# One transfer in place of two for the first slot of a three-slot ring, in a weighted-mean kernel

## The diff under test

The transfers of 2 and 5 chunks into slot 0 are replaced by one of 7, like that of every other slot. A partition then gets rows 7p to 7p+6 of the first 896 rows in one piece of 16,128 bytes, in place of pieces of 4,608 and 11,520 bytes. The semaphore of slot 0 counts 16 less.

```diff
-FIRST_PIECES = [2, 5]
...
-def landed(slot, round):
-    return (round + (len(FIRST_PIECES) if slot == 0 else 1)) * 16
+def landed(round):
+    return (round + 1) * 16
...
-            for i, n in enumerate(FIRST_PIECES):
-                first = sum(FIRST_PIECES[:i])
-                sp.dma_start(ring[:, 0, first:first + n], rows_of(first * P, n)).then_inc(slot_loaded[0], 16)
-            for s in range(1, SLOTS):
+            for s in range(SLOTS):
                 sp.dma_start(ring[:, s], rows_of(s * CHUNKS * P, CHUNKS)).then_inc(slot_loaded[s], 16)
...
-                    pe.wait_ge(slot_loaded[s], landed(s, r))
+                    pe.wait_ge(slot_loaded[s], landed(r))
...
-                    dve.wait_ge(slot_loaded[s], landed(s, r))
+                    dve.wait_ge(slot_loaded[s], landed(r))
...
-                    pool.wait_ge(slot_loaded[s], landed(s, r))
+                    pool.wait_ge(slot_loaded[s], landed(r))
```

More of the change, by code:

```diff
@@ L34 @@
 TAIL_END = SHRINKING_END + TAIL * P
-assert 0 <= TAIL_END - BUCKETS < P and GROUPS == TILES * TILE_GROUPS and sum(FIRST_PIECES) == CHUNKS
+assert 0 <= TAIL_END - BUCKETS < P and GROUPS == TILES * TILE_GROUPS
 LANES = 2
```

## The program it belongs to

```python
out = jnp.matmul(inputs, embeddings)
s = jnp.sum(inputs, axis=-1, keepdims=True)
out = jnp.where(s > 0, out / s, jnp.zeros_like(out))
```

## The kernel as it stood

| | before |
|---|---|
| time, median of 3 runs (lowest to highest) | 76.67 us (76.58 to 76.67) |
| the profiled execution: its own time / its span | 76.87 us / 75.1 us |
| mean DMA rate over the span | 387 GB/s |
| PE busy | 52.1 us (69%) |
| DVE busy | 45.6 us (61%) |
| POOL busy | 34.5 us (46%) |
| share of the DMA queue of the loads | 92.3% of 16 engines |

### Its profile

How to read it: one execution, slowest core, us unless ns; L and a number is a source line. 1 busy time by engine, 2 the same in 40 slices (tenths; PEclk the granted TensorE clock), 3 DMA queues, 4 the chain that set the end, 5 groups by cost and what they waited for, 6 DMA issues and landing times.

```text
span 75.1 us, 949 instructions
## 1 busy us (share of the span) xinstructions
PE 52.1 (69%) x312; PEld 18.9 (25%) x312; DVE 45.6 (61%) x51; ACT 2.5 (3%) x5; POOL 34.5 (46%) x36
## 2 busy tenths in 40 slices
PE   0000899966939849589396793975939949999930
PEld 0000223302203113032130221312203113648920
DVE  4400882946919649288393791955919649899150
ACT  6000000000000000000000000000000000003020
POOL 6100752916609349085291661925709349850000
DMA  0999999999999999999999999999999999999402
GB/s 17 381 401 438 447 421 430 447 430 421 421 412 447 430 438 447 412 430 412 438 430 438 430 438 430 421 421 412 438 430 438 401 417 400 409 392 386 155 0 70
DMA packets 3601, 29.05 MB, mean 387 GB/s; under 512 B 400, under 2 KB 912, under 8 KB 1936
## 3 DMA queue, kind: packets, MB, share of 16 engines
q1 hardware_dynamic: 3456, 28.97, 92.3%
q10 hardware_dynamic: 144, 0.07, 0.3%
HBM read 28.90 MB, written 0.13 MB: 387 GB/s over the span
## 4 chain that ended last, share of the span: by engine, by line
DMA 63%; PE 29%; SPq 2%; DVE 1%; issue 1%; DVEq 0%
DMA ring<-packed_dram 63%; PE products L156 24%; PE by_row L164 5%; SPq L129 1%; SPq L131 1%; DVE scale L248 0%; DVE result L257 0%; SPq L135 0%; DVE positive L240 0%; DVE inverse L242 0%; DVEq L247 0%; DVEq L239 0%
## 5 line engine op out<-in xcount | busy, mean ns | idle before, releaser
L156 PE MATMUL products<-ring 128*64 128x512 f32 x168 | 44.9, 628 | 19.8 <-DMA ring<-packed_dram 19.8
L210 DVE TENSOR_TENSOR lane_acc<-ring,lane_acc 128x1024 f32<-128x1024 f32 (+1 forms) x36 | 37.8, 1051 | 23.7 <-DMA ring<-packed_dram 22.9
L277 POOL TENSOR_TENSOR pool_acc<-ring,pool_acc 128x512 f32<-128x512 f32 x24 | 30.6, 1276 | 30.9 <-DMA ring<-packed_dram 30.0
L156 PEld LDWEIGHTS products<-ring 128*64 128x64 f32 x168 | 13.0, 143 | 50.9 <-DMA ring<-packed_dram 28.9
L156 PE MATMUL products<-shrinking 128*64 128x512 f32 x16 | 4.3, 598 | 0.0
L210 DVE TENSOR_TENSOR lane_acc<-shrinking,lane_acc 128x1024 f32<-128x1024 f32 x3 | 3.7, 1229 | 0.4 <-DVE lane_acc L210 0.3
L164 PE MATMUL by_row<-tail 128*64 128x65 f32 x96 | 3.7, 223 | 0.0
L164 PEld LDWEIGHTS by_row<-tail 128*64 128x64 f32 x96 | 3.3, 138 | 0.4 <-issue 0.4
L266 ACT COPY turned_in<-products 128x256 f32<-128x256 f32 x2 | 0.7, 388 | 66.2 <-PE products L156 66.2
L277 POOL TENSOR_TENSOR pool_acc<-shrinking,pool_acc 128x512 f32<-128x512 f32 x2 | 2.5, 1274 | 0.4 <-DMA shrinking<-packed_dram 0.3
L156 PEld LDWEIGHTS products<-shrinking 128*64 128x64 f32 x16 | 1.9, 136 | 1.6 <-issue 0.5
(11 more groups left out here) (13 smaller groups left out, 3.1 us busy)
## 6 DMA issues: line engine op xcount, KB each, us to landing
ring<-packed_dram SPq DMA_DIRECT2D x11, 2016.0 KB, 10.6
ring<-packed_dram SPq DMA_DIRECT2D x1, 1440.0 KB, 6.6
tail<-packed_dram SPq DMA_DIRECT2D x5, 288.0 KB, 15.7
shrinking<-packed_dram SPq DMA_DIRECT2D x1, 1152.0 KB, 12.8
shrinking<-packed_dram SPq DMA_DIRECT2D x2, 576.0 KB, 14.4
ring<-packed_dram SPq DMA_DIRECT2D x1, 576.0 KB, 3.6
tail<-packed_dram SPq DMA_DIRECT2D x1, 160.0 KB, 15.9
tail<-packed_dram SPq DMA_DIRECT2D x1, 128.0 KB, 12.5
```

Of the source, the lines that this page charges most:

```text
L156: return nc.tensor.matmul(products[DIM * tile:DIM * (tile + 1), :], chunk[:, 0:DIM], chunk[:, DIM:], start=False, stop=False, skip_group_c ...
L210: nc.vector.tensor_tensor(lane_acc[:, 0:lanes, :], chunks, lane_acc[:, 0:lanes, :], ALU.add).then_inc(vector_added, 1)
L277: nc.gpsimd.tensor_tensor(pool_acc[:, :], chunk, pool_acc[:, :], ALU.add).then_inc(pool_added, 1)
```

## Forecast, written ahead of the run

The prediction took the stream of loads to bound the kernel, so only its start could matter; 0.03 us for the issue less 0.07 us for the ramp gave -0.04 us, hence 76.63 us, range 76.38 to 76.88 us.

## Measured

New time over old: 1.0119, so slower.

| | before | after |
|---|---|---|
| time, median | 76.62 us (76.56 to 76.67) | 77.56 us (77.54 to 77.77) |
| ratio to before, 95% interval | | 1.0119 (1.0105 to 1.0133) |
| the profiled execution: time / span | 76.87 / 75.1 us | 77.77 / 76.0 us |
| busy PE, DVE, POOL | 52.1, 45.6, 34.5 us | 52.1, 45.6, 34.5 us |

The kernel became slower by 0.94 us. All of the loss arises in the first microseconds. These are the stretches of the kernel after that answer to the earlier trace rows: stretch, busy time of each engine, granted clock, DMA share, GB/s.

The account below looks back on a forecast made before the run.

Parts of the forecast that it names:

- the readers waited for both transfers anyway: At slot 0, no reader gets anything earlier by design: TensorE already waited for both pieces and began at 7.81 us.
- the refills have slack: First refill was issued at 13.89 us, 3.6 us ahead of slot 2's landing, so a small shift of slot 0 starves nothing.
- The term for the issue: At the start of the stream, setting up a first transfer of 7 chunks costs about 0.03 us, up to 0.1.
- the second term: At the start of the stream, one transfer fewer and longer pieces may shorten the ramp, credited with 0.07 us gained.
- The way to the slower side: Engines start after whole-transfer preparation, 16,128-byte pieces reach full rate later: stream slides about 0.25 us; slower by over 0.2%: 0.24.

## Looking back

### Why the prediction was wrong

The prediction said 76.63 us (76.38 to 76.88) and most likely no measurable difference; measured were 77.56 us against 76.62 us, 1.2% slower. The start of the stream was the right place to look, and what happens there had the wrong sign.

**What held.** The prediction said that the stream of loads bounds the kernel, that the readers waited for both transfers anyway, and that only the start of the stream can move the end. So it was: the engines' busy times are unchanged, and the loss is there when the first multiplication starts, 9.02 us against 7.81. It said that the refills have slack; the change issued the first refill later, at 14.67 us in place of 13.89, still 3.95 us ahead of the landing of the third slot at 18.62 us, and the rate stayed full (435 GB/s from 12 to 17 us).

**The term for the issue**, that a larger first transfer takes longer to set up, was put at +0.03 us, up to 0.1. It is nil: the first issue took 0.39 us in both kernels, and the first packets began at 1.76 and 1.78 us.

**The step that failed** is the second term: that one transfer fewer and longer pieces "may shorten the ramp", credited with -0.07 us: a third of the 0.21 us that the stream of the kernel before lacked from 2.0 to 2.5 us, with nothing measured behind the third or its sign. It had the wrong sign and was small by more than ten times. The ramp grew. From 1.5 to 4.0 us the loads of the kernel before began 867 KB, those of the kernel after 597 KB; the 270 KB are 0.63 us of full stream, and nothing more is missing from 4 to 6 us. The rest of the 1.21 us is unevenness: the sixteen DMA engines completed slot 0 within 0.45 us of each other before (6.96 to 7.41 us) and within 1.36 us after (7.26 to 8.62 us), and every slot waits for the last engine. Some 0.22 us come back by 33 us, because the kernel before lost as much there, so 0.92 to 0.94 us reach the end.

**The way to the slower side was named and undersized.** The prediction's strongest opposite was that the engines start only once the whole large transfer is prepared and that the first packets of 16,128 bytes reach full rate later, at 0.25 us and 76.9 us. The first half didn't happen (1.76 and 1.78 us); the second did, at nearly four times the size. The prediction took the ramp that the profile of before showed as the ramp that any first transfer has, when it is a property of what the first transfer reads.

**The main cause** is where in memory the first transfer's reads lie when the sixteen engines start together: 128 pieces spread over 2.06 MB in place of 128 over 0.59 MB. With one transfer and the same packets of 16,128 bytes, but partitions starting 4,608 bytes apart (slot 0 then holds repeated rows, so that this kernel only measures), it took 76.56 us, the same as before (ratio 0.9992, 0.9978 to 1.0007), and the packets begun in the first microsecond took 0.79 us each in place of 1.37. Only the addresses differ between that kernel and the changed one. So neither the single transfer nor the length of packets costs anything by itself. The spread alone isn't the whole either: with two transfers of 2 and 5 chunks spaced like the changed kernel, the kernel took 76.90 us. The spread costs 0.3 us with first packets of 4,608 bytes in two transfers and 1.0 us (77.56 against 76.56) with 16,128 in one. What makes up the difference, the length of the packets or the single transfer, isn't shown: with two transfers, of 5 and then 2 chunks, and first packets of 11,520 bytes it was 77.40 us, which speaks for length, though the first transfer also grew; with one transfer of packets of 5,376 bytes that reaches over 2.06 MB it was 77.38 us, which speaks against length alone.

**What stays open.** The run with close addresses read the same 0.6 MB up to four times, so that repeated bytes, and not closeness, could be what helped it. Its first 16 packets, all begun before any had ended, took 0.83 us each, so closeness seems to help at least there. No run read long packets from distinct bytes packed close together. Why spread reads are slow only at the start of the stream, and not after 4 us, no run shows. It isn't that any first traffic is slow: with a load of 64 KB issued ahead of the whole slot the start stayed slow (first multiplication at 9.16 us, time 77.94 us). A page that bears on it is the Trainium skill's "DMA: Bandwidth & Descriptors", section "Latency and other measured facts". It reports that copies whose partitions lie a large power of two apart in memory run at a fraction of the rate, and calls aliasing of the memory's channels an inference. Here 16,128 bytes apart cost nothing in the full stream (435 GB/s from 12 to 17 us), so what this case shows is a cost of starting only. Whether the same mechanism is behind it, no run here shows.

### What to carry to other kernels

In a kernel that is bound by its loads, whatever delays the first slot reaches the end, and merging transfers isn't free there: putting 2 + 5 chunks together cost 0.94 us of 76.6 us, and of the sizes tried for the first piece a middle one is best (1, 2, 5 and 7 chunks first: 76.93, 76.62, 77.40 and 77.56 us). Read the first two microseconds of the stream in sums over several stretches, count completions to see how uneven the engines are, and treat the ramp as depending on what the first transfer reads. When a transfer's shape is varied in an experiment, packet length, spacing, extent and number of transfers move together unless each is held; here the run with 5 chunks first (77.40 us) would alone have put the loss down to the length of the first packets, and the run with long packets from close addresses (76.56 us) showed none.

### What the runs showed of the hardware that was not expected

- Lateness of one DMA engine lasts. In the changed kernel the last of the 16 completions of slot 0 came 1.36 us behind the first and 1.2 us later than in the kernel before. The spread was still 1.34 to 1.36 us in the thirteen transfers behind it, so in this stream the late engine never caught up.
- Cutting a transfer by partitions, 32 and then 96 of 128, halved the rate of the second of the two transfers: 223 GB/s from 5 to 11 us with the engines 98.3% occupied and packets of 16,128 bytes at 1.14 us in place of 0.60. The kernel took 80.91 us.
- A source of several pieces per partition took a little longer to issue as the first load: 0.45 us for seven rows or three distant thirds, against 0.39 us for a whole slot in one piece. Three adjacent thirds with gaps took 0.65 us, but in that execution the plain issue behind it took 0.59 us too, so it isn't the pattern alone.
